# Routing the second-last group inside the last attention element, and writing fill rows by DMAs of SyncE and ScalarE

**Profiler page.** One profiled execution on the slowest core, in us unless ns is written; L12 is line 12 of the kernel. 1 busy time (PEld: TensorE's weight loads), 2 busy tenths in 40 slices (PEclk: granted clock), 3 DMA queues, 4 the chain that ended last, 5 costly groups with the idle time before them and its releaser, 6 DMA issues.

```text
span 1398.6 us, 33624 instructions
## 1 busy us (share of the span) xinstructions
PE 1249.7 (89%) x12768; PEld 746.7 (53%) x12768; DVE 986.4 (71%) x2295; ACT 856.3 (61%) x1453; POOL 574.3 (41%) x576
## 2 busy tenths in 40 slices
PE   5899899989999999999999999999999999179990
PEld 1355555545555555555555555555555555158880
DVE  6687666777778777778787878787878782434443
ACT  1277666666766676667676777666777768035550
POOL 6335334332643264335433543354336403624440
PEclk9999999999999999999999999999999999589995
DMA  5766555666666666666766566657676663212215
GB/s 106 94 77 84 66 70 70 73 80 80 92 80 80 80 92 80 80 80 86 86 79 81 87 85 79 81 78 91 76 87 94 84 70 120 73 48 56 60 53 148
DMA packets 94508, 114.26 MB, mean 82 GB/s; under 512 B 38368, under 2 KB 63584, under 8 KB 94222
## 3 DMA queue, kind: packets, MB, share of 16 engines
q1 hardware_dynamic: 88494, 103.77, 54.2%
q0 software_dynamic: 5408, 8.15, 2.5%
q10 hardware_dynamic: 448, 0.20, 0.1%
HBM read 25.57 MB, written 10.30 MB: 26 GB/s over the span
## 4 chain that ended last, share of the span: by engine, by line
PE 70%; DVE 16%; issue 5%; ACT 3%; POOL 2%; DMA 2%; SPq 1%; ACTq 0%; POOLq 0%; DVEq 0%
PE ps L1458 18%; PE ps L1345 16%; PE ps L1444 16%; DVE maxes L979 12%; PE ps L1510 5%; PE ps L1334 4%; PE ps L1323 4%; PE ps L1521 3%; POOL sorted_rows L592 2%; PE ps L1530 1%; SPq L554 1%; ACT probs L792 1%; DVE stats L964 1%; DVE xs L1020 1%; PE ps L1391 1%
## 5 line engine op out<-in xcount | busy, mean ns | idle before, releaser
L979 DVE TENSOR_REDUCE maxes<-ps 128x1 f32<-128x482 f32 (+3 forms) x1248 | 753.5, 650 | 213.2 <-PE ps L1345 208.2
L792 ACT ACTIVATE probs<-ps 128x800 f32<-128x800 f32 (+1 forms) x768 | 617.2, 840 | 218.3 <-PE ps L1444 213.7
L1345 PE MATMUL ps<-k_hi,q_block 128*128 128x482 bf16 (+3 forms) x1248 | 416.2, 384 | 38.7 <-DVE maxes L979 14.2
L1444 PE MATMUL ps<-q_stack,k_stack 98*128 98x200 bf16 (+1 forms) x3072 | 363.0, 251 | 5.5 <-issue 4.6
L1458 PE MATMUL ps<-probs,v_ones 128*32 128x200 f32 x6144 | 344.4, 340 | 4.6 <-issue 4.6
L1444 PEld LDWEIGHTS ps<-q_stack,k_stack 98*128 98x128 bf16 (+1 forms) x3072 | 271.3, 102 | 103.0 <-issue 51.6
L616 POOL TENSOR_TENSOR k_mid<-k_full,k_hi 128x361 bf16<-128x361 f32 x128 | 112.1, 876 | 422.7 <-ACT k_hi L718 422.7
L1458 PEld LDWEIGHTS ps<-probs,v_ones 128*32 128x32 f32 x6144 | 160.7, 109 | 150.9 <-issue 77.2
L1345 PEld LDWEIGHTS ps<-k_hi,q_block 128*128 128x128 bf16 (+1 forms) x1248 | 110.7, 99 | 204.0 <-DVE maxes L979 94.4
L621 POOL TENSOR_TENSOR k_lo<-k_rest,k_mid 128x361 bf16<-128x361 f32 x128 | 112.6, 879 | 10.0
L618 POOL TENSOR_TENSOR k_rest<-k_full,k_hi 128x361 f32<-128x361 f32 x128 | 112.3, 877 | 0.0
(11 more groups left out here) (141 smaller groups left out, 851.2 us busy)
## 6 DMA issues: line engine op xcount, KB each, us to landing
k_stack<-k_hi SPq DMA_DIRECT2D x96, 361.0 KB, 8.7
k_stack<-k_mid SPq DMA_DIRECT2D x64, 361.0 KB, 15.0
ctx<-in_ctx_t SPq DMA_DIRECT2D x64, 180.5 KB, 3.5
k_stack<-k_lo SPq DMA_DIRECT2D x32, 361.0 KB, 17.6
q_stack<-q_part SPq DMA_DIRECT2D x384, 12.5 KB
v_ones<-sorted_rows SPq DMA_DIRECT2D x57, 65.0 KB
k_stack<-expert_out SPq DMA_DIRECT2D x16, 200.0 KB
k_stack<-in_w_t SPq DMA_DIRECT2D x1, 2816.0 KB, 10.7
```

Source lines behind the costliest of these rows:

```text
L792: act.activation(probs[0:r, u % 4, :].rearrange("p (a n) -> p a n", a=2), ps[0:r, 2 * (u % 2):2 * (u % 2) + 2, 0:CT], ACT.Exp).then_inc(ex ...
L979: dve.tensor_reduce(maxes[0:r, b % 2, t, c:c + 1], ps[0:r, BANKS["s", b, n][0], 0:CH[c]], AX.X, ALU.max).then_inc(sm_taken, 1)
L1345: pe.matmul(ps[0:r, BANKS["s", b, n][0], 0:CH[c]], rows, k_hi[:, b % 2, CO[c]:CO[c] + CH[c]], start=True, stop=True).then_inc(sm_made, 1)
L1444: mm = pe.matmul(ps[0:r, 2 * (u % 2) + n // 2, (n % 2) * PW:(n % 2 + 1) * PW], k_stack[0:KROWS, i % 2, hp, at_:at_ + r], q_stack[0:KROWS, ...
```

**Timings so far.**

| what | before |
|---|---|
| time, median of 3 runs | 1398.08 us (1390.11 to 1399.25) |
| time of the profiled execution | 1400.43 us |
| span of the profiled execution | 1398.6 us |
| mean granted TensorE clock | 0.967 of full speed |
| TensorE matmul busy | 1249.7 us (89%) |
| VectorE busy | 986.4 us (71%) |
| ScalarE busy | 856.3 us (61%) |
| GpSimd busy | 574.3 us (41%) |
| 1138 to 1160 us: TensorE busy, granted clock | 21.56 of 22.00 us, 1.00 |
| 1191 to 1232 us: TensorE busy, granted clock | 4.72 of 41.00 us, 0.50 |
| 1239 to 1362 us: TensorE busy, granted clock | 122.83 of 123.00 us, 1.00 |

**Computes.**

```python
x = x + jnp.tanh(g_xattn[0]) * xattn(layernorm(x), ctx_512, Wq, Wkv, Wo)     # 16 heads, 1444 keys
x = x + jnp.tanh(g_ffn[0]) * ffn(layernorm(x), wqkv, w1, w2)
# ffn, for each token:
q, k, v = split(h @ wqkv.T, 3)                                               # 8 values each
logits = einsum('ej,j->e', softmax(q[:, None] * k[None, :]), v)
top_logits, idx = top_k(logits, 2)
scores = softmax(top_logits)
out = sum(scores[n] * ((silu(a) * g) @ w2[idx[n]].T) for n in (0, 1))        # a, g = split(h @ w1[idx[n]].T, 2)
```

**Modification.** The second-last group (elements 28 to 30) gets its norm, choice, count and places inside the stages of element 31, and its entry leaves the tail. The fill rows are no longer sixteen scatters of GpSimd at places worked out per partition (two per expert, once the second-last group is counted). They are eight plain DMAs of 128 rows, one per expert, behind the last group's count (r27): four on SyncE and four on ScalarE, each at a row address that the engine loads into a register. GpSimd clears the zeros behind the last group's root, no longer ahead of the second-last group's scatters.

```diff
--- before.py
+++ after.py
@@ -164,11 +164,12 @@
             for m, name in enumerate(ROUTE_2, 1):
                 then(last, m // 2 if g == A_LAST - 1 else m, g, name)
         elif g == A_LAST:
-            for m, names in ((5, ["l1", "l2"]), (6, ["l3", "l4"]), (7, ["l5", "l6"]), (8, ["l7", "l8", "l9"]),
-                             (9, ["l10", "l11"])):
+            for m, names in ((4, LN_A[:6]), (5, LN_A[6:]), (8, ROUTE_1[:3]), (9, ROUTE_1[3:12]),
+                             (10, ROUTE_1[12:]), (11, ROUTE_2)):
                 then(at, m, g, *names)
-            put(at, 10, "a", ("n", g, 0))
-            put(at, 11, "a", ("r", g, 0))
+            put(at, 7, "a", ("n", g, 0))
+            put(at, 8, "a", ("r", g, 0))
+            put(at, 11, "b", ("c", g, 0))
     return plan, steps
 
 
@@ -176,7 +177,7 @@
 FIRST = [("k", 0, 0), ("k", 0, 1), ("x", 0, 0), ("q", 0, 0)] + [("s", 0, n) for n in range(SM)] + [("m", 0, 0)] \
     + [("k", 1, 0), ("k", 1, 1)] + [("s", 1, n) for n in range(4)] + [("v", 0, 0), ("v", 0, 1)] \
     + [("s", 1, n) for n in range(4, AHEAD)]
-TAIL = [("o", B - 1, 0), ("c", A_LAST, 0), ("z", B - 1, 0), ("y", B - 1, 0), ("n", LAST, 0), ("r", LAST, 0), ("c", LAST, 0)]
+TAIL = [("o", B - 1, 0), ("z", B - 1, 0), ("y", B - 1, 0), ("n", LAST, 0), ("r", LAST, 0), ("c", LAST, 0)]
 
 
 def lay_out():
@@ -287,7 +288,7 @@
         run = sb("run", [128, E])
         over = sb("over", [1, E])
         place = sb("place", [NQ, 2, 2, G], U32)
-        fill_place = sb("fill_place", [128, 2 * E], U32)
+        fill_at = sb("fill_at", [1, E], I32)
         table = sb("table", [1, 2, TILES], I32)
         t_gate = sb("t_gate", [128, SLOTS])
         t_dest = sb("t_dest", [128, SLOTS], U32)
@@ -457,6 +458,14 @@
 
             return sum(2 * len(group) for group in GROUPS[g % 2:g:2])
 
+        def fill(eng, experts):
+
+            eng.wait_ge(zeros_ready, 2)
+            eng.wait_ge(fill_ready, 1)
+            for e in experts:
+                row = eng.value_load(fill_at[0:1, e:e + 1], min_val=0, max_val=e * REGION + TOK)
+                eng.dma_start(rows_d[bass.ds(row, 128), :], zeros[:, e, :]).then_inc(fill_out, DMA)
+
         def tiles(body, lag=0):
 
             for s in range(TILES + lag):
@@ -532,8 +541,9 @@
             sp.wait_ge(zeros_ready, 2)
             sp.dma_start(rows_d[E * REGION:E * REGION + SPARE * 128].rearrange("(t p) r -> p t r", p=128),
                          zeros[:, E:E + SPARE, :]).then_inc(spare_out, DMA)
+            fill(sp, range(0, E // 2))
             sp.wait_ge(spare_out, DMA)
-            sp.wait_ge(fill_out, 2 * E * DMA)
+            sp.wait_ge(fill_out, E * DMA)
             for par in (0, 1):
                 sp.wait_ge(rows_out[par], puts[par] * DMA)
             sp.wait_ge(table_ready, 2)
@@ -644,19 +654,12 @@
                 if i >= 4 and OF[i - 4][1] == len(GROUPS[OF[i - 4][0]]) - 1:
                     put_rows(OF[i - 4][0])
 
+            put_rows(A_LAST)
+            root(LAST)
             pool.wait_ge(st_made, B * UNITS)
             pool.memset(zeros, 0.0).then_inc(zeros_ready, 1)
             pool.wait_ge(zeros_ready, 1)
             pool.tensor_copy(zeros[:, :, D + 1], const("spare")).then_inc(zeros_ready, 1)
-            put_rows(A_LAST)
-
-            pool.wait_ge(zeros_ready, 2)
-            pool.wait_ge(fill_ready, 1)
-            for n in range(2 * E):
-                if n == 2:
-                    root(LAST)
-                scatter(rows_d, fill_place[:, n:n + 1], zeros[:, n % E, :], fill_out)
-            pool.wait_ge(fill_out, 2 * E * DMA)
             put_rows(LAST)
 
             def put_tile(s, turn, slot):
@@ -832,9 +835,7 @@
                         elif name == "r21":
                             exp_ratio(g)
 
-            exp_products(A_LAST)
             copy_o(B - 1)
-            exp_ratio(A_LAST)
             for kind, b, n in TAIL:
                 if kind == "z":
                     take_heads(b)
@@ -846,6 +847,7 @@
                     exp_ratio(b)
                 elif kind == "c":
                     take_spots(b)
+            fill(act, range(E // 2, E))
 
             def take_x(s):
                 act.wait_ge(t_x_turned, s + 1)
@@ -1225,19 +1227,14 @@
                     for g, name in STEPS.get((i, m), ()):
                         step_of(g, name)
 
-            for name in ROUTE_1:
-                step_of(A_LAST, name)
             for use in TAIL:
                 take(*use)
                 if use[0] == "c":
                     for name in ROUTE_2:
-                        step_of(use[1], name)
-                    if use[1] == A_LAST:
-                        after()
-                        dve.tensor_tensor(fill_place[:].rearrange("p (n e) -> p n e", e=E),
-                                          run[:].unsqueeze(1).to_broadcast([128, 2, E]),
-                                          const("fill").rearrange("p (n e) -> p n e", e=E), ALU.add) \
-                            .then_inc(fill_ready, 1)
+                        step_of(LAST, name)
+                        if name == "r27":
+                            after()
+                            dve.tensor_copy(fill_at[:], run[0:1, :]).then_inc(fill_ready, 1)
                 elif use[0] == "y":
                     for name in LN_A:
                         step_of(LAST, name)
```

**Effect.** The edit saved 1.0% of the run time.

The changed kernel takes 1379.71 us (median of 9 runs, 1376.86 to 1383.65) against 1396.77 us (9 runs, 1387.92 to 1399.25). The ratio is 0.9897 with a 95% interval of 0.9875 to 0.9919, which is 14.4 us of 1396.77 (11.3 to 17.5). That is faster by about 1%, and the interval does not exclude a gain just under 1%.

The account below looks back on a forecast made before the run. The prediction took GpSimd's queue to hold the first tile load while TensorE has no work; root 7.8 us earlier, plus 6.7 saved behind the places, less 0.2, makes 14.3 us saved: 1384 us, range 1378 to 1391.

Parts of the forecast that it names:

- 14.3 us less waiting ahead of the expert tiles: Between attention and expert tiles: the first tile load comes 14.3 us earlier, from 7.8 + 6.7 - 0.2.
- the first scatter of the second-last group: GpSimd, after routing inside element 31: the six scatters start at about 1188.5 us, against 1194.07 before.
- the end of the last group's root: GpSimd's queue ahead of the tiles: the root ends near 1196.9 us, 7.8 us earlier.
- 1.2 us of attention: Element 31: ScalarE waits for the exponent's input, giving back about 1.2 us, already counted in the scatters' start.
- the chain of 10.1 us: From the end of the last group's root to its places: 10.1 us, expected to stay.
- copying the row addresses: Between the last group's root and its places: 0.2 us added to the chain.
- 7.5 us instead of 14.2: From the last group's places to the first tile load: 7.5 us instead of 14.2, saving 6.7.
- fourteen fills between the places and the load: GpSimd's queue before the change: fourteen fills, a 2.30 us wait and two row scatters ahead of the first load.
- four register loads with their DMAs on each queue: SyncE and ScalarE, behind the places: four address loads with their fill DMAs on each queue take 5.5 us.
- 2.3 to land: Behind the issued fill DMAs, ahead of the first tile load: 2.3 us to land.
- the point that was named: Whole kernel: a predicted time of 1384 us.
- the same work: Expert tiles behind the first load: unchanged work, with no gain counted there.

**Why the prediction was right, and where a step missed.**

The prediction said 1384 us (1378 to 1391), by 14.3 us less waiting ahead of the expert tiles; the kernel took 1379.71, and by the ratio it saves 14.4 us (11.3 to 17.5).

**The main cause.** In the stretch between the attention and the expert tiles one engine's queue, GpSimd's, set when SyncE could load the first tile: six scatters, two fills, the last group's root, fourteen more fills and two scatters, one behind the other. The change shortens that path by 14.3 us. Measured from ScalarE's copy of element 30's sums, the first tile load moved from 64.0 to 49.7 us. With only the second-last group routed inside element 31, and the sixteen fills left on GpSimd, it stood at 58.7 us (5.3 saved). With only the fills written by DMAs of SyncE and ScalarE, and that group routed behind the attention, it stood at 55.2 us (8.75 saved). The two add up to 14.05 of the 14.3, as they should on one serial chain. That neither does it alone is also in the times, as ratios to the kernel before: 0.9963 (0.9943 to 0.9983) and 0.9959 (0.9939 to 0.9978), against 0.9897 for both. Of 1396.41 us those two are 5.2 and 5.7 us, together 10.9; intervals that wide hold the 14.4, but they do not show the sum, which rests on the traces.

**Early scatters, an earlier root.** The prediction put the first scatter of the second-last group 5.6 us earlier, and the end of the last group's root, with two fills fewer ahead of it, 7.8 us earlier. Measured from the copy they came 5.6 and 8.2 us earlier. That the root's place on GpSimd's queue counts was shown by moving it in front of the last three of the six scatters: against the changed kernel it ended 2.9 us earlier and the first load came 3.5 us earlier, which the change had left on that queue.

**What the early routing costs.** The prediction gave back 1.2 us of attention, because ScalarE waits for routing steps inside element 31. From the copy of element 30's sums to that of element 31's it is 22.8 us in the changed kernel (1156.98 to 1179.80) and 21.0 before (1165.05 to 1186.10): 1.8 us more, so the term was 0.6 us too small. The waits of ScalarE in the changed kernel, between 1158 and 1182 us (line that waited, what ended the wait, us in total, times, longest), name the two steps; before the change both stood behind the attention's last exponent.

```profile
ACT pick L788 <- DVE pick L1149: 1.4, 1, 1.4
...
ACT outer L783 <- DVE outer L1116: 0.5, 1, 0.5
```

It cost nothing at the end, since the last group's variance, which follows from this attention, was ready at 1184.85 us and its root was held by the scatters until 1187.83, 3.0 us later.

**From the root to the places: a step that missed.** The prediction kept the chain of 10.1 us and added 0.2 us for copying the row addresses. It grew by 0.6 us, to 10.7. The missing term is GpSimd's clearing of the zeros. The change moved it behind the last root, and there it runs beside the last group's norm products on VectorE, which took 1.13 us and ended at 1190.35 us, right behind the clearing at 1190.20. Before the change they took 0.50 us:

```profile
1205.51 0.50 DVE L1070 TENSOR_SCALAR choice<-xs,ln 100x256 f32<-100x256 f32 x1
```

With the clearing put back ahead of the scatters, and all else as in the changed kernel, the products took 0.41 us and the chain 10.0 us. So the copy of the addresses cost less than the 0.2 us set down for it.

**From the places to the first load.** The prediction said 7.5 us instead of 14.2, and 7.5 was measured, but its parts were not as it put them. It placed fourteen fills between the places and the load before the change. In that trace eight of the fourteen start ahead of the end of the places (1214.82 us), beside the last group's chain, and only six behind it; the 14.2 us stand all the same, since they are a difference of two rows. For the new path it took 5.5 us for four register loads with their DMAs on each queue and 2.3 to land, which make 7.8; the 7.5 fits if the fills start 0.3 us ahead of the places. In the trace of the changed kernel the addresses were written 0.5 us ahead of the end of the places (1198.61 against 1199.15), four DMAs had been issued by ScalarE 4.9 us later (1203.55), the last landed 2.3 us behind that (1205.86), and 0.8 us passed until SyncE, which loads a register first, issued the tile (1206.64). Issuing was over-sized by 0.6 us, and SyncE's own 0.8 us had been left out. The 7.5 was therefore met by misses that cancel, and so was the sum: the root came 0.4 us earlier than forecast, and the chain behind it took 0.4 us more. The path was right; the agreement to a tenth is luck.

What made the DMAs cheaper is not that one of them is cheap to issue. SyncE's four start within 3.71 us, first issue to the end of the last, so little more than 1.1 us apart (1199.7 to 1203.1 us in the rows of that line), and GpSimd's fill scatters follow each other every 1.28 us. But two queues issue four each, side by side, where one issued sixteen, fourteen of them between the root and the last rows. How much is due to half as many fills, and how much to the two queues, no run tells apart; eight starts at 1.1 us on one queue would take some 9 us instead of the 4.9 measured (an estimate). The Trainium skill, "DMA: Bandwidth & Descriptors", section "Issuing engines are not separate DMA queues", says that starting DMAs on several engines saves only the time that the sequencer takes to start them, usually small beside the DMA itself. The trace of before shows a case where it is not small: on GpSimd a fill starts every 1.28 us, sixteen of them about 20 us, with 2.3 us for one to land.

**The number.** The time came out 4 us below the point that was named, although the sum was met. The start of the copy of element 30's sums, which all six traces reach by the same plan, lay anywhere between 1151.55 and 1166.87 us. The median of before moved too, from 1398.08 with 3 runs to 1396.77 with 9. The medians of 9 runs differ by 17.1 us; a difference of medians from so few runs holds several microseconds of this spread, and the ratio's 14.4 us and the trace's 14.3 agree.

The tiles behind the first load were expected to be the same work: they took 169.6 us to the end of the span before and 168.5 after. The kernels with one part alone took 169.7 and 170.8, so the 1.1 us is not put down to the change.

**What to carry to other kernels.**

Where one engine's queue bridges two stages, count what stands on it in order: with eight fill DMAs on two idle queues in place of sixteen scatters of 1.28 us each the first tile load came 8.75 us sooner, and with six scatters started 5.4 us sooner it came 5.3 us sooner, since that queue held the load. When the traces of two kernels differ, first find an event ahead of the change and measure from there; here it took 8.07 us off a difference of 23.5. Before a clearing or a copy is moved to another place on GpSimd, look at what VectorE does at that place.

**What the runs showed of the hardware that was not expected.**

A VectorE product with a scalar (tensor_scalar, fp32, from SBUF to SBUF) can be held until a clearing on GpSimd that began ahead of it is done. With 100x256 elements it took 1.13 us beside the clearing and ended 0.15 us behind it, against 0.41 us with the clearing elsewhere; with 100x3 elements it took 1.00 us and ended 0.02 us behind it, against 0.17. Beside the same clearing a tensor_scalar of 100x1 (1188.84 us, 0.15 us) and products of two tensors (0.16 us) were not held up. The Trainium skill, "SBUF — State Buffer", section "Who interferes with whom", says that VectorE's two-port modes, which tensor_scalar can enter, and GpSimd share one pair of ports, that whoever starts first keeps it for the whole instruction, and that a two-input operation is held only by a GpSimd instruction that reads. The rows agree as far as they go: the two held products are tensor_scalar, and the clearing, which only writes, held no product of two tensors. No run here puts a two-input product beside a long GpSimd instruction that reads, and the 100x1 row shows that not every tensor_scalar is held.

The attention of elements 0 to 30, the same plan in all six kernels, ended at times 15.3 us apart between the profiled executions (1151.55 to 1166.87). In the traces of before and after the 8.07 us grew between element 1 (copy of its sums at 133.29 and 133.30 us) and element 18 (751.64 and 743.57), and not from there to element 30. The granted clock goes with a part of this. Read in stretches of 25 us from 125 to 1150 us, the earliest of the six (the changed kernel with its last root ahead of three of the six scatters) is at 1.00 throughout, and the two latest (the kernel before, and the one with only the routing moved) have four and three stretches at 0.93 or 0.86. But the changed kernel is 5.4 us behind the earliest with only 0.98 and 0.95 in two stretches, so the clock is not shown to be all of it, and no run changed it alone.
